# Attention scores in 32-row tiles with one score buffer, and the mix ahead of the next scores

### What does this kernel compute?

```python
for e in range(e_total):                      # expert attention, 16 heads of 8
    member = (top2 == e).any(-1)
    ...
    att = jnp.einsum('bqhd,bkhd->bhqk', q, k) * sm_scale
    att = jnp.where(validg[:, None, None, :], att, -1000000000.0)
    att = jax.nn.softmax(att, axis=-1)
    y = jnp.einsum('bhqk,bkhd->bqhd', att, v).reshape(b, s, d)
    y = y @ wo[e] + bo[e]
    out = out.at[bidx, order].add(wg[..., None] * y)

energy = jnp.einsum('nqhd,nkhd->nhqk', q, k)  # masked cross attention, 16 heads of 8
energy = jnp.where(mask == 0, jnp.float32(-1e+20), energy)
attn = jax.nn.softmax(energy / jnp.sqrt(jnp.float32(EMBED)), axis=3)
out = jnp.einsum('nhqk,nkhd->nqhd', attn, v).reshape(N, Q, EMBED)
return out @ W_out.T + b_out
```

### Which lines change?

- The score buffers become one PSUM tensor of four banks, `ps4`. Both stages use columns 0 to 255 of each bank, so one unit's 1024 scores fill parts of all four banks and there is one buffer in place of two; the other stages see two buffers as before.
- Expert scores are computed in 16 tiles of 32 rows x 32 columns with 256 moving columns (mask matmul, then score matmul), in place of 4 tiles of 64 x 64 with 512. The key tile has 4 heads in place of 8.
- Masked scores use 8 tiles of 32 x 64 with 256 moving columns, in place of 4 tiles with 512; a unit's heads are two of each row group. Its mask matmul is four of 256 columns in place of two of 512.
- `score(n + 1)` waits for `shift(n)` in place of `shift(n - 1)`.
- On TensorE `mix(n - 1)` goes ahead of `score(n + 1)`. The order on VectorE and ScalarE, and what `mix` waits for, stay.
- In the router part, `batch` is loaded to three further row groups in place of one, and `neg` to four in place of two: four small DMAs more.

```diff
-        psS = [es.enter_context(nc.psum_tensor(f"scores{i}", [P, UCOL], F32)) for i in range(2)]
+        ps4 = es.enter_context(nc.psum_tensor("scores", [P, 4, 512], F32))
+        psS = [ps4[:, 2 * i:2 * i + 2, :].rearrange("p b c -> p (b c)") for i in range(2)]
...
-                    sp.dma_start(K.W[64:64 + TB, lo:lo + P], K.A["wpack"][0:TB, lo:lo + P]).then_inc(s["batch"], 16)
+                    for r in range(1, 4):
+                        sp.dma_start(K.W[32 * r:32 * r + TB, lo:lo + P], K.A["wpack"][0:TB, lo:lo + P]).then_inc(s["batch"], 16)
...
-                    for r in range(2):
-                        sp.dma_start(neg[64 * r:64 * r + TB, :, :], scratch).then_inc(s["row"], 16)
-                    sp.wait_ge(s["row"], 32)
+                    for r in range(4):
+                        sp.dma_start(neg[32 * r:32 * r + TB, :, :], scratch).then_inc(s["row"], 16)
+                    sp.wait_ge(s["row"], 64)
...
-            U, TOTAL, TILE_S = E0, TILES * E0, 4
+            U, TOTAL, TILE_S = E0, TILES * E0, 1
...
-            RK = sb("RK", [P, 2, TB, 8, S])
+            RK = sb("RK", [P, 2, TB, 4, S])
...
-                        wait(pe, s["shifted"], n - 1)
+                        wait(pe, s["shifted"], n)
                         pe.wait_ge(s["qout"], t + 1)
                         pe.wait_ge(s["kbd"], n + 1)
-                        quarters = [(r, b) for b in range(TB) for r in range(2)]
-                        bank = lambda r, b: K.psS[n % 2][64 * b:64 * b + 64, r * 512:(r + 1) * 512]
-                        for r, b in quarters:
-                            rows = slice(64 * r, 64 * r + 64)
-                            pe.matmul(bank(r, b).rearrange("p (h k) -> p h k", h=8), batch[rows, 64 * b:64 * b + 64],
-                                      bc(neg[rows, n, :].unsqueeze(1), [64, 8, S]), start=True, stop=False,
+                        tiles = [(r, c, slice(32 * r, 32 * r + 32), slice(32 * c, 32 * c + 32)) for c in range(4) for r in range(4)]
+                        bank = lambda r, cols: K.ps4[cols, r, 0:256]
+                        for r, c, rows, cols in tiles:
+                            pe.matmul(bank(r, cols).rearrange("p (h k) -> p h k", h=4), batch[rows, cols],
+                                      bc(neg[rows, n, :].unsqueeze(1), [32, 4, S]), start=True, stop=False,
                                       skip_group_check=True)
-                        for r, b in quarters:
-                            rows = slice(64 * r, 64 * r + 64)
-                            pe.matmul(bank(r, b), QT[rows, t % 2, e, 64 * b:64 * b + 64],
-                                      RK[rows, n % 2, b, :, :].rearrange("p h k -> p (h k)"), start=False, stop=True,
-                                      skip_group_check=True).then_inc(s["scored"], 1)
+                        for r, c, rows, cols in tiles:
+                            last = pe.matmul(bank(r, cols), QT[rows, t % 2, e, cols],
+                                             RK[rows, n % 2, c // 2, :, :].rearrange("p h k -> p (h k)"), start=False, stop=True,
+                                             skip_group_check=True)
+                        last.then_inc(s["scored"], 1)
...
                     for n in range(TOTAL + U + 1):
                         t, u = divmod(n, U)
+                        mix(n - 1)
                         score(n + 1)
-                        mix(n - 1)
                         turn(n)
...
-                        sc = K.psS[n % 2][:, :].rearrange("p (h k) -> p h k", h=HEADS)
-                        pr = Pr[:, n % 2, :].rearrange("p (h k) -> p h k", h=HEADS)
+                        sc = K.ps4[:, :, 0:256].rearrange("p r (h k) -> p r h k", h=4)
+                        pr = Pr[:, n % 2, :].rearrange("p (r h k) -> p r h k", r=4, h=4)
...
@@ the masked stage, the same order and waits
-                    wait(pe, s["shifted"], n - 1)
-                    for c in range(2):
-                        pe.matmul(K.psS[n % 2][:, c * 512:(c + 1) * 512].rearrange("p (h k) -> p h k", h=4), identb[:, :],
-                                  bc(neg[:, t, :].unsqueeze(1), [P, 4, KEYS]), start=True, stop=False, skip_group_check=True)
+                    wait(pe, s["shifted"], n)
+                    bank = lambda r, rows: K.ps4[rows, r, 0:256]
+                    for r in range(4):
+                        pe.matmul(bank(r, slice(0, P)).rearrange("p (h k) -> p h k", h=2), identb[:, :],
+                                  bc(neg[:, t, :].unsqueeze(1), [P, 2, KEYS]), start=True, stop=False, skip_group_check=True)
                     pe.wait_ge(s["kin"], t + 1)
                     for b in range(TB):
-                        for g in range(2):
-                            rows = slice(64 * u + 32 * g, 64 * u + 32 * g + 32)
...
+                        for r in range(4):
+                            rows = slice(32 * r, 32 * r + 32)
+                            last = pe.matmul(bank(r, slice(64 * b, 64 * b + 64)),
+                                             K.XnT[rows, t * P + 64 * b:t * P + 64 * b + 64],
+                                             RK[rows, t % 2, b, 2 * u:2 * u + 2, :].rearrange("p h k -> p (h k)"), start=False,
+                                             stop=True, skip_group_check=True)
+                    last.then_inc(s["scored"], 1)
...
                     t, u = divmod(n, U)
+                    mix(n - 1)
                     score(n + 1)
-                    mix(n - 1)
                     turn(n)
```

More of the change, by code:

```diff
@@ L174, in build @@
         shared = dict(nc=nc, A=A, out=out, es=es, early=early, sb=sb, sems=sems, W=W, R=R, X=X, XnT=XnT, ctx=ctx, ctxT=ctxT, nhalf=nhalf, w=w, row=row,
-                     ident=ident, psS=psS, psT=psT, psO=psO, psM=psM, dram=dram)
+                     ident=ident, ps4=ps4, psS=psS, psT=psT, psO=psO, psM=psM, dram=dram)
         K = type("K", (), shared)
@@ L1124, in _ @@
                     act.copy(bvb[:, :, :], K.psO[:, :].rearrange("p (e d) -> p e d", e=E0))
-                    act.wait_ge(s["batch"], 16)
+                    act.wait_ge(s["batch"], 48)
                     act.copy(batch[:, :], w("batch"))
@@ L1167, in keys @@
                         pool.tensor_tensor(RK[:, n % 2, :, :, :],
-                                           bc(Ks[:, t % 2, e, :].rearrange("p (b k) -> p b k", b=TB).unsqueeze(2), [P, TB, 8, S]),
-                                           bc(w("mask8").unsqueeze(1).unsqueeze(3), [P, TB, 8, S]), ALU.mult).then_inc(
+                                           bc(Ks[:, t % 2, e, :].rearrange("p (b k) -> p b k", b=TB).unsqueeze(2), [P, TB, 4, S]),
+                                           bc(w("quadmask").unsqueeze(1).unsqueeze(3), [P, TB, 4, S]), ALU.mult).then_inc(
                                                s["kbd"], 1)
@@ L1384, in shift @@
                             return
-                        sc = K.psS[n % 2][:, :].rearrange("p (h k) -> p h k", h=HEADS)
-                        pr = Pr[:, n % 2, :].rearrange("p (h k) -> p h k", h=HEADS)
-                        top = mx[:, n % 2, :]
+                        sc = K.ps4[:, :, 0:256].rearrange("p r (h k) -> p r h k", h=4)
+                        pr = Pr[:, n % 2, :].rearrange("p (r h k) -> p r h k", r=4, h=4)
+                        top = mx[:, n % 2, :].rearrange("p (r h) -> p r h", r=4)
                         dve.wait_ge(s["scored"], TILE_S * (n + 1))
@@ L1392, in shift @@
                         dve.wait_ge(s["maxed"], n + 1)
-                        dve.tensor_tensor(pr, sc, bc(top.unsqueeze(2), [P, HEADS, S]), ALU.subtract).then_inc(s["shifted"], 1)
+                        dve.tensor_tensor(pr, sc, bc(top.unsqueeze(3), [P, 4, 4, S]), ALU.subtract).then_inc(s["shifted"], 1)
                     def finish(t):
@@ L1446, in stage_cross_masked @@
         sb = lambda n, sh, dt=F32: st.enter_context(nc.sbuf_tensor("x4_" + n, sh, dt))
-        U, TOTAL, HALF, TILE_S = 2, TILES * 2, HEADS // 2, 4
+        U, TOTAL, HALF, TILE_S = 2, TILES * 2, HEADS // 2, 1
         SCALE = 1.0 / float(D) ** 0.5
@@ L1529, in mix @@
                                                  PT[:, n % 2, h * P + 64 * b:h * P + 64 * b + 64],
-                                                 V1[:, t % 2, b, HALF * u + h, :], start=True, stop=True)
+                                                 V1[:, t % 2, b, 4 * (h // 2) + 2 * u + h % 2, :], start=True, stop=True)
                                 if h == HALF - 1:
@@ L1595, in shift @@
                         return
-                    sc = K.psS[n % 2][:, :].rearrange("p (h k) -> p h k", h=HALF)
-                    pr = Pr[:, n % 2, :].rearrange("p (h k) -> p h k", h=HALF)
-                    top = mx[:, n % 2, :]
+                    sc = K.ps4[:, :, 0:256].rearrange("p r (h k) -> p r h k", h=2)
+                    pr = Pr[:, n % 2, :].rearrange("p (r h k) -> p r h k", r=4, h=2)
```

(8 more changed lines are left out.)

### What does the profiler show before the change?

One profiled execution on the slowest core, in us unless ns is written; L12 is line 12 of the kernel. 1 busy time (PEld: TensorE's weight loads), 2 busy tenths in 40 slices (PEclk: granted clock), 3 DMA queues, 4 the chain that ended last, 5 costly groups with the idle time before them and its releaser, 6 DMA issues. The chain is left out here.

```text
span 1408.2 us, 28700 instructions
## 1 busy us (share of the span) xinstructions
PE 1120.0 (80%) x11582; PEld 798.1 (57%) x11582; DVE 762.7 (54%) x1528; ACT 552.1 (39%) x996; POOL 523.2 (37%) x492
## 2 busy tenths in 40 slices
PE   1899999986763899999995999968993482758784
PEld 0888888864553566666664466632552251536553
DVE  2255555554853577777775588755783682601110
ACT  0355555542331355555553355523441141311121
POOL 1122322231473366666664223140330570270255
PEclk9999999998985799999997599968996696678887
DMA  9000000000000100000000000029322007010343
GB/s 318 1 1 1 2 1 1 1 1 0 1 1 1 31 1 2 2 3 2 2 2 1 1 2 2 2 80 354 101 67 61 31 22 161 30 55 23 93 74 53
DMA packets 42606, 56.02 MB, mean 40 GB/s; under 512 B 3286, under 2 KB 33368, under 8 KB 42072
## 3 DMA queue, kind: packets, MB, share of 16 engines
q1 hardware_dynamic: 37132, 50.01, 11.9%
q0 software_dynamic: 5344, 4.18, 2.1%
HBM read 31.13 MB, written 24.09 MB: 39 GB/s over the span
## 5 line engine op out<-in xcount | busy, mean ns | idle before, releaser
L1167 POOL TENSOR_TENSOR e_RK<-e_Ks,W 128x1024 f32<-128x1024 f32 x64 | 121.1, 1903 | 36.5 <-DVE e_Ks L1365 23.0
L430 POOL TENSOR_TENSOR c_P<-c_P,c_rl 128x1024 f32<-128x1024 f32 x32 | 60.7, 1897 | 142.3 <-DVE c_rl L574 142.3
L1323 ACT COPY e_PT<-probsT 128x512 f32<-128x512 f32 x128 | 68.8, 589 | 110.6 <-PE probsT L1259 110.6
L1390 DVE TENSOR_REDUCE e_mx<-scores 128x16 f32<-128x1024 f32 x64 | 78.4, 1225 | 56.7 <-PE scores L1248 56.7
L268 PE MATMUL scores<-W,n_xn 128*128 128x128 f32 x80 | 22.2, 433 | 96.3 <-DVE n_xn L248 57.6
L1273 PEld LDWEIGHTS mixed<-e_Vbd,e_PT 128*64 128x64 f32 x2048 | 64.9, 138 | 52.3 <-issue 48.7
L571 DVE TENSOR_REDUCE c_rl<-c_P 128x8 f32<-128x1024 f32 x32 | 39.1, 1220 | 81.9 <-ACT c_P L345 81.9
L467 PEld LDWEIGHTS misc<-c_xs,c_AQ 128*128 128x128 f32 x488 | 63.0, 196 | 34.5 <-issue 33.5
L1393 DVE TENSOR_TENSOR e_P<-scores,e_mx 128x1024 f32<-128x1024 f32 x64 | 78.4, 1225 | 7.3 <-PE probsT L1259 0.5
L1259 PE MATMUL probsT<-W,e_P 128*128 128x128 f32 x512 | 70.0, 280 | 10.3 <-ACT e_P L1330 10.3
L2449 POOL DMA_INDIRECT hbm_sum<-e_yo,e_ids x30 | 46.8, 1561 | 82.3 <-DVE e_yo L2429 72.7
(11 more groups left out here) (330 smaller groups left out, 2599.9 us busy)
## 6 DMA issues: line engine op xcount, KB each, us to landing
hbm_dist<-u_Z SPq DMA_DIRECT2D x16, 768.0 KB, 6.6
u_S<-hbm_dist SPq DMA_DIRECT2D x64, 128.0 KB, 2.9
e_w<-in_w SPq DMA_DIRECT2D x12, 256.0 KB, 2.9
W<-in_wpack SPq DMA_DIRECT2D x1, 2489.0 KB
W<-in_wpack SPq DMA_DIRECT2D x1, 2048.0 KB, 8.7
hbm_slots<-r_blank SPq DMA_DIRECT2D x6, 337.5 KB
e_xin<-hbm_slots SPq DMA_DIRECT2D x6, 337.5 KB, 3.4
R<-in_rpack SPq DMA_DIRECT2D x1, 1218.0 KB, 13.8
```

Of the source, the lines that this page charges most:

```text
L430: pool.tensor_tensor(pr, pr, bc(rl[:, a.up, :].unsqueeze(2), [P, PAIRS, KEYS]), ALU.mult).then_inc(s["scaled"], 1)
L1167: pool.tensor_tensor(RK[:, n % 2, :, :, :], bc(Ks[:, t % 2, e, :].rearrange("p (b k) -> p b k", b=TB).unsqueeze(2), [P, TB, 8, S]), bc(w(" ...
L1323: act.copy(PT[:, n % 2, half * 512:(half + 1) * 512], K.psT[:, half * 512:(half + 1) * 512]).then_inc(s["tcopied"], 1)
L1390: dve.tensor_reduce(top, sc, AX.X, ALU.max).then_inc(s["maxed"], 1)
```

### How fast was the old version?

| what | value |
|---|---|
| median of 3 runs (lowest to highest) | 1408.63 us (1397.03 to 1411.93) |
| profiled execution, its span | 1409.98 us, 1408.2 us |
| mean granted TensorE clock over the span | 0.88 |
| expert scores, L1248, first to last start | 468.8 to 745.0 us, 64 units |
| masked scores, L1502, first to last start | 777.1 to 905.7 us, 32 units |
| 500 to 560 us: busy PE, DVE, ACT, POOL; clock | 57.96, 45.59, 35.95, 37.41 us; 1.00 |
| 850 to 900 us: busy PE, DVE, ACT, POOL; clock | 48.28, 40.62, 27.55, 13.53 us; 1.00 |
| 785 to 800 us: busy PE, DVE, ACT, POOL; clock | 15.00, 5.57, 5.65, 2.25 us; 0.50 |

### Faster or slower?

The kernel now needs 13.0% more time.

The changed kernel takes 1591.61 us (median of 10, 1584.24 to 1596.6) against 1408.9 us before (median of 10). The ratio is 1.1297 with a 95% interval of 1.1261 to 1.1334: 183 us slower. The profiled execution has a span of 1586.3 us. Executions that took over 1.5% more than the fastest of their kernel, at a lower granted clock, are left out of every ratio in this document.

What follows compares the result with a forecast made beforehand. TensorE bounded the expert stage before; the change makes each unit a serial TensorE-VectorE loop. Expert +71 us and masked +56 us make 127, so 1535; 10 more for the clock gives 1545 us, between 1500 and 1600.

Steps and rivals of the forecast that it cites:

- The main cause: Expert and masked stages: every unit runs in series between TensorE and VectorE, +71 us and +56 us, together 127 us.
- The single score buffer: Both stages: with one buffer the scores of n+1 wait for the shift of n; no separate size given.
- The rival in which the normalise is not what the mix waits for: Both stages: only shorter scores count, about 0.4 us a unit gained in the expert stage, 1382 us; faster by over 1%: 0.03.
- Scores in the expert stage: Expert stage: the 1.42 us from first score matmul to reduce should fall to an estimated 0.9.
- the 5.5 forecast for a unit at the full clock: Expert stage: serial loop of 5.13 us, 5.5 with output projection and residual adds once in four units, against 4.39.
- the 5.9 summed from full-clock blocks: Masked stage: shift and normalise 2.95, hand-over 0.15, mix 1.03, mask and scores 1.3, per-tile work 0.45 us; against 4.15.
- an allowance of 10 us: Whole kernel: 10 us added because TensorE then idles in every unit and the granted clock may fall.
- The us or two expected of the four added small DMAs: Ahead of the expert stage: four more small DMAs cost a us or two.

### Why the time rose as predicted, and why by more

**The main cause, that TensorE and VectorE wait for each other in turn in every unit, was forecast and is shown.** It is the new order on TensorE, with the mix of the unit before ahead of the next scores. The mix of unit n may not overwrite the one bank of mixed values before VectorE has normalised n-1, and VectorE does that only behind the shift of n+1. With the mix ahead of the scores of n+2, those scores wait for that normalise as well, and the shift of n+2 waits for the scores. Reduce, subtract, normalise, mix and scores then run in series: 5.30 us for an expert unit without an output projection, at the full clock. Before, TensorE's blocks alone had set the pace, at 4.38 us a unit on the mean (276.2 / 63; the forecast rounded it to 4.39). With the order alone put back, the kernel takes 1394.34 us in place of 1591.61. With the order as changed but VectorE's normalise ahead of its shift, it takes 1406.73 and 1415.11 us in two executions. With the order alone changed in the old kernel, it takes 1667.68 us.

**The single score buffer is not the cause.** The forecast named it, beside the order, as one of two changes that close the loop. The order alone closes it, with two score buffers in place. The single buffer alone, in the old kernel, costs 1.6% (1430.46 us). Together with the small tiles, in the old order, the kernel is 0.9% faster than before (1394.34 us). The Trainium skill ("Perfetto Trace Analysis", section "Matmuls") advises that independent matmul groups rotate through different PSUM banks, so that their evacuation overlaps the next group's matmuls. The runs agree in the sign: 22 us lost without that overlap. The larger cost came from the bank that had never been rotated, that of the mixed values, once the order made its evacuation block the scores.

**The rival in which the normalise is not what the mix waits for fell.** It gave 1382 us. The trace of the changed kernel has 57 waits of the mix for the normalise in 350 us of the expert stage, 86.7 us in all.

**Three sizes were off, all the same way**, so the measured 1592 us lies 47 us above the forecast of 1545, inside the range of 1500 to 1600:

- Scores in the expert stage: 0.9 us from the first score matmul to the reduce had been forecast, an estimate without a working; 1.07 was measured (526.62 to 527.69), 11 us over 64 units. Half the columns and four times the tiles made the block 0.96 us long in place of 1.19, not half as long. The 32 records of the 16 score matmuls, two for each, took 0.91 us, although one record alone took 0.37 us. The Trainium skill ("TensorE: Matmul & The Clock Gate", section "Part 3: Packing small matmuls — row/col tiling") says that matmuls on different tiles of the array run concurrently. The trace agrees in that: on the whole array two records of 512 columns took 1.02 us (528.51 us in the changed kernel), so 32 records of 256 columns, one after the other, would take about 8 us by estimate.
- The clock in the expert stage: it fell to 0.94. With idle TensorE filled by matmuls whose results nothing reads (1568.39 us for the kernel) it was 1.00 and a unit took 5.68 in place of 5.91 us, so 15 us. The 5.68 us are the 5.5 forecast for a unit at the full clock plus the 0.17 us of the scores.
- The clock in the masked stage, the largest: 6.81 us a unit against the 5.9 summed from full-clock blocks, 29 us. At the half level the mask and score blocks took 2.08 us (1000.61 to 1002.69) against 1.16 us at the full one (1001.56 to 1002.72 with idle TensorE filled). These blocks, like the mix, are links of the loop, so each loses its extra time in full.

That the clock is to blame for all of the 29 us can be read from VectorE's idle time ahead of its reduce, in the changed kernel and, in the last three lines, with idle TensorE filled:

```profile
902.47 0.22 DVE L1630 TENSOR_TENSOR x_o<-mixed,x_rl 128x64 f32<-128x64 f32 x1
905.53 1.23 DVE L1604 TENSOR_REDUCE x_mx<-scores 128x8 f32<-128x1024 f32 x1 [2.83 <-PE scores L1504]
908.76 0.23 DVE L1630 TENSOR_TENSOR x_o<-mixed,x_rl 128x64 f32<-128x64 f32 x1
913.17 1.22 DVE L1604 TENSOR_REDUCE x_mx<-scores 128x8 f32<-128x1024 f32 x1 [4.19 <-PE scores L1504]
920.90 1.23 DVE L1604 TENSOR_REDUCE x_mx<-scores 128x8 f32<-128x1024 f32 x1 [4.80 <-PE scores L1504]
...
948.36 0.22 DVE L1638 TENSOR_TENSOR x_o<-mixed,x_rl 128x64 f32<-128x64 f32 x1
951.10 1.23 DVE L1612 TENSOR_REDUCE x_mx<-scores 128x8 f32<-128x1024 f32 x1 [2.52 <-PE scores L1508]
953.80 0.22 DVE L1638 TENSOR_TENSOR x_o<-mixed,x_rl 128x64 f32<-128x64 f32 x1
```

VectorE's own part of a turn does not change with the clock. It idles 2.83 us in a turn with an output projection and residual add whose TensorE blocks ran at the full clock, and 4.80 us at the half level; in a turn without them it idles 2.52 and 4.19 us. The two turns at the full clock, from one normalise to the next, are 6.29 us (902.47 to 908.76) and 5.44 us (948.36 to 953.80 with idle TensorE filled). Their mean is 5.87 us, the 5.9 of the forecast, and a unit took 6.81 us.

So the terms of the loop were right but for the scores, and the term that was mis-sized was the clock: an allowance of 10 us had been made, and the two terms above are 44. With them and the 11 us for the scores the sum is 1545 - 10 + 44 + 11 = 1590 us. The us or two expected of the four added small DMAs do not show.

### What carries over to other kernels?

Before a producer's step is moved ahead of another on one engine, list what the moved step waits for and where the other engine does that in its own order; if it stands behind the consumer of the step that was overtaken, both engines run in series. Either order of the two TensorE steps was good here (1394 us with the scores first, about 1411 us with the mix first), provided that VectorE's order matched. With the mix first, VectorE has to normalise ahead of its shift. When a change makes TensorE wait in every unit, price its blocks at the lower clock too, since blocks on a loop pay for it in full.

### What was not expected of the hardware?

The clock fell although the single waits were short. In the changed kernel the longest wait of the mix was 2.7 us and TensorE was 75% busy, yet the masked stage had a mean clock of 0.71, with 0.50 from 910 to 920 and from 950 to 960 us. With the order alone changed, the masked stage stayed at 0.50 for 250 us with TensorE 83% busy (207.44 of 250 us by these records, whose matmuls are longer for the very reason of the clock). With idle TensorE filled the clock rose, so the idle time matters, but what decides between the two levels is not shown by these runs. The Trainium skill ("TensorE: Matmul & The Clock Gate", section "What's actually happening") states two levels, 1.2 and 2.4 GHz. The trace agrees: in the changed kernel eight transposes took 1.09 us where the clock was 1.00 and 1.97 us where it was 0.50.

VectorE's reading of 1024 scores spread over four banks costs the same as over two: the reduce of the expert stage has a mean of 1225 ns before and after.
